# Sorting edge records: the loads of ids move from SyncE's queue to ScalarE's, a group further ahead

**Profiler page.** The page is one execution under the profiler, slowest core; times in us unless marked ns, Lnnn a source line. Parts: engine busy times, 40 slices in busy tenths (PEclk is TensorE's granted clock), DMA queues, the critical chain, the costliest instruction groups (busy, mean ns, idle before and its releaser), DMA issues. The chain is left out here.

```text
span 23048.5 us, 371307 instructions
## 1 busy us (share of the span) xinstructions
PE 12864.9 (56%) x76034; PEld 9943.0 (43%) x76035; DVE 8520.6 (37%) x33126; ACT 3852.9 (17%) x9613; POOL 9828.0 (43%) x10418
## 2 busy tenths in 40 slices
PE   3444443444444444445555556777777777777773
PEld 2222223333333333335555544555555555555552
DVE  4333343332333333335545544333333333333333
ACT  0000001111111111100000002233333333333331
POOL 2444444444444444444444420344444444444440
PEclk9655556666666666667777778677677777777775
DMA  6222222222222222234444430111111131111131
GB/s 231 35 35 35 37 42 56 69 68 68 68 69 68 69 68 68 68 84 113 114 113 114 114 73 15 43 44 44 45 44 45 44 44 45 45 45 45 44 44 30
DMA packets 3234314, 1465.86 MB, mean 64 GB/s; under 512 B 2388398, under 2 KB 3029362, under 8 KB 3233775
## 3 DMA queue, kind: packets, MB, share of 16 engines
q1 hardware_dynamic: 2794486, 548.09, 12.8%
q0 software_dynamic: 386304, 796.93, 12.7%
q10 hardware_dynamic: 53492, 120.52, 1.5%
HBM read 1108.06 MB, written 467.75 MB: 68 GB/s over the span
## 5 line engine op out<-in xcount | busy, mean ns | idle before, releaser
L1522 POOL DMA_INDIRECT ring<-q_rows,small x3556 | 3369.8, 948 | 4597.3 <-ACT ring L1616 3609.8
L1562 PE MATMUL bank<-w,ring 64*128 64x129 f32 x7112 | 2334.8, 420 | 2074.4 <-DVE ring L1476 1183.7
L1562 PEld LDWEIGHTS bank<-w,ring 64*128 64x128 f32 x7112 | 1450.0, 254 | 2754.8 <-issue 1323.8
L876 PE MATMUL bank<-ident_b,ring 128*128 128x128 bf16 x3332 | 489.1, 298 | 3578.9 <-DVE ring L825 2241.1
L698 POOL DMA_INDIRECT ring<-in_x,small x1664 | 1572.5, 945 | 1926.7 <-DVE small L595 1276.3
L1080 POOL DMA_INDIRECT ring<-in_x,small x1664 | 1572.1, 945 | 1889.4 <-DVE small L1016 1244.4
L1475 DVE TENSOR_TENSOR ring<-bank,ring 128x256 f32<-128x256 f32 x1778 | 729.7, 419 | 4387.0 <-DMA edges_b<-ring,small 3651.7
L945 POOL DMA_INDIRECT edges_a<-ring,small x1664 | 1598.3, 961 | 1750.9 <-ACT ring L933 1300.5
L945 POOL DMA_INDIRECT edges_b<-ring,small x1664 | 1598.3, 961 | 1664.6 <-ACT ring L933 1212.7
L1100 PE MATMUL bank<-p,ring 128*128 128x129 f32 x8320 | 1482.8, 342 | 1463.7 <-issue 986.1
L1100 PEld LDWEIGHTS bank<-p,ring 128*128 128x128 f32 x8320 | 1387.3, 255 | 1505.3 <-issue 1505.2
(11 more groups left out here) (249 smaller groups left out, 23114.3 us busy)
## 6 DMA issues: line engine op xcount, KB each, us to landing
p<-edges_b SPq DMA_DIRECT2D x525, 262.0 KB
p<-edges_a SPq DMA_DIRECT2D x520, 262.0 KB
ring<-ids_by_dst SPq DMA_DIRECT2D x8360, 1.0 KB
ring<-bonds_by_dst SPq DMA_DIRECT2D x3328, 32.0 KB
bonds_by_dst<-in_bond ACTq DMA_DIRECT2D x5, 20625.0 KB
ring<-edges_a SPq DMA_DIRECT2D x1792, 33.0 KB
ring<-edges_b SPq DMA_DIRECT2D x1776, 33.0 KB
ring<-q_rows,small POOLq DMA_INDIRECT x3556
```

Source lines behind the costliest of these rows:

```text
L1522: pool.indirect_dma_start(out=gath[:, k, 0:D], out_offset=None, in_=c.q_dram, in_offset=bass.IndirectOffsetOnAxis(ap=gidx[g][:, k % HALF:k ...
L1562: nc.tensor.matmul(out, bond, c.weight(W_1C, D + 1, BOND), start=True, stop=False, skip_group_check=True)
```

**Old kernel.**

| what | before |
| --- | --- |
| time, median of 3 runs | 23,088.97 us (23,025.8 to 23,107.62) |
| the profiled execution, its time | 23,050.08 us |
| its span in the trace | 23,048.5 us |
| transposes of the sort (L876), first to last | 3,596.9 to 10,109.6 us |
| 7,000 to 8,000 us: GpSimd, TensorE, VectorE, ScalarE busy | 492.33, 430.77, 306.63, 150.71 us |
| granted TensorE clock in that stretch | 0.67 |
| DMA busy share in that stretch | 0.26 |

**Computes.**

```python
a_in = seg_mean(feat_in[src], dst, N)
a_out = seg_mean(feat_out[dst], src, N)
h = gru_cell(concat(a_in, a_out), h)          # then x = layernorm(x + h)
...
w = sigmoid(bond @ Wa + ba)
m = (relu(concat(x[src], x[dst], bond) @ W1 + b1) @ W2 + b2) * w
x = layernorm(x + x + segment_sum(m, src, N))
```

**Modification.** The eight loads of a group of ids go from SyncE's program to ScalarE's. ScalarE loads the ids of both groups of the first turn at the start, and in each group, ahead of the copies of its first quad, the ids of the same group of the next turn. Before, a group's ids were issued one group ahead. SyncE keeps the loads of bonds. At its end ScalarE waits for the ids loaded beyond the last turn.

```diff
-            def load_ids(i, g):
-                starts = slot_values(c, mybir.EngineType.SP, D_STARTS, i * RING + g * HALF, HALF)
-                sp.wait_ge(s_idf, i * 2 + (g + 1))
-                for k, start in zip(range(g * HALF, (g + 1) * HALF), starts):
-                    sp.dma_start(ids[:, k, :], c.ids_d[bass.ds(start, P), :]).then_inc(s_ids[k], 16)
...
-            load_ids(0, 0)
             for part in range(SPARTS):
...
                 with sp.Fori(part * (TURNS // SPARTS), (part + 1) * (TURNS // SPARTS)) as i:
-                    load_ids(i, 1)
                     load_bonds(i, 0)
-                    load_ids(i + 1, 0)
                     load_bonds(i, 1)
...
+            def load_ids(i, g):
+                starts = slot_values(c, mybir.EngineType.Activation, D_STARTS, i * RING + g * HALF, HALF)
+                act.wait_ge(s_idf, i * 2 + (g + 1))
+                for k, start in zip(range(g * HALF, (g + 1) * HALF), starts):
+                    act.dma_start(ids[:, k, :], c.ids_d[bass.ds(start, P), :]).then_inc(s_ids[k], 16)
+
+            for g in range(2):
+                load_ids(0, g)
             copy_hot(0, 0)
             with act.Fori(0, TURNS) as i:
                 for q in range(QUADS):
+                    if q % 2 == 0:
+                        load_ids(i + 1, q // 2)
                     copy_hot(i + (q + 1) // QUADS, (q + 1) % QUADS)
...
+            for k in range(RING):
+                act.wait_ge(s_ids[k], 16 * TURNS + 16)
```

**Effect.** The kernel now needs 4.4% less time.

| what | before | after |
| --- | --- | --- |
| time, median of 4 runs on one chip | 23,098.29 us (23,025.8 to 23,108.11) | 22,070.74 us (22,041.76 to 22,109.56) |
| ratio, 95% interval | | 0.9563 (0.9536 to 0.9589) |
| span of the profiled run | 23,048.5 us | 22,046.0 us |
| first to last scatter of the sort | 6,518 us | 5,485 us |
| that by 416 groups of eight slots | 15.67 us | 13.19 us |

The kernel got faster by 1,028 us, and the sort alone is shorter by 6,518 - 5,485 = 1,033 us: the whole gain lies there. The last five lines are worked out from the start times of scatters and DMA issues in the traces.

The account below looks back on a forecast made before the run. The prediction took SyncE's queue as the bound before and ScalarE after: 15.6 - 12.6 = 3.0 us, times 416 groups, about 1,250 us saved, 23,089 - 1,250 = 21,840 us, range 20,800 to 22,950.

Parts of the forecast that it names:

- The main cause: In the sort, SyncE's queue looks like the bound: its issues fill the whole 15.35 us period with no long gap.
- Nothing is loaded ahead: In the sort, the decode of ids starts about a microsecond after the last ids load was issued.
- Eight loads take 8 us on ScalarE as on SyncE: A sort group's ids loads, moved to ScalarE, take 8 us there if each costs the same as on SyncE.
- ScalarE becomes the bound, at 12.6 us a group: In the sort, ScalarE's ids, addresses and copies, issued in order, make 12.6 to 12.7 us, more than GpSimd's 9.9.
- The 1.4 us for addresses: Estimated time on ScalarE per sort group for the addresses of the ids loads: 1.4 us.
- The 3.2 us for the copies of two quads: ScalarE's copies in a sort group, issued after its ids loads: 8009.33 - 8006.09 = 3.2 us.
- If the ids issue on ScalarE as fast as bonds on SyncE, GpSimd bounds: Other case for the sort: GpSimd's 9.9 us a group bounds, and the time falls to about 20,750 us.
- The sum: Sort saving of 3.0 us a group times 416, about 1,250 us; the stages before and after do not change.

**Why the prediction was right in its direction and close in its size.**

**The main cause: right.** The prediction took SyncE's queue for the bound, because its issues followed one another for a whole group with no long gap. That is what the measured gain comes from. With the move to ScalarE's queue alone, the ids loaded no further ahead than before, the kernel ran at 0.9589 of the time before, as with the whole change (0.9563); with the ids loaded further ahead but left on SyncE it ran at 1.0129; with four more small loads a group on SyncE it took 23,579.45 us in its one run, where the kernel before took 22,909.55 us on the same chip. Before, SyncE issued a bond load a median of 23.7 us after the start of the scatter that frees its slot, and never less than 16 us after: it was late without waiting for anything. After the change these are 4.2 us, and now it waits for slots. A bond load is issued 22.3 us ahead of the scatter of its slot in place of 7.8 us, and ScalarE's 837.3 us of waiting for bonds in 1,000 us is gone. The Trainium skill, "DMA: Bandwidth & Descriptors", section "Issuing engines are not separate DMA queues", says that issuing from several engines only saves the sequencer's time to start a DMA. By that rule the trace agrees: the DMA engines were busy 0.26 of the stretch, and it was the sequencer's time that ran out. The Trainium skill calls that time usually small beside the DMA itself; here eight issues of 1 KB took 7.9 us of a group of 15.67 us and were part of the bound, so the measurement decides.

**"Nothing is loaded ahead": true and without weight.** VectorE's wait for ids was as long (283.0 us in 1,000 us) in the kernel that had the full gain with the queue alone changed as in the one before (280.2 us). It ran beside the true bound.

**Eight loads take 8 us on ScalarE as on SyncE: wrong.** This is the first term that failed. From first to eighth issue they took a median of 7.9 us on SyncE before, but on ScalarE 6.0 us in the changed kernel, and 3.5 us with the queue alone changed. The microsecond per load was no fixed price of a load of ids. Before, SyncE issued 95% of its ids, but 13% of its bonds, within 2 us after the start of a scatter, and eight bonds took 4.1 us. In the sort of the kernel before, of SyncE's register instructions and DMA issues begun within 2 us after the start of a scatter 2,549 of 11,295 took over 0.6 us, of those begun later 2 of 9,660. That is not the whole of it: with the queue alone changed ScalarE issued 84% of its ids in those 2 us, and still took 3.5 us for eight. Whether the engine or the place in the row of scatters makes the difference, no run separates.

**ScalarE becomes the bound, at 12.6 us a group: wrong.** The group came out at 13.19 us, near the forecast, but not for this reason, and that was luck. All three terms of the 12.6 us were too large. The loads measured 6.0 us in place of 8. The 1.4 us for addresses was an estimate with no row beside it; a load of eight addresses into registers took 0.55 us on ScalarE in the changed kernel. The 3.2 us for the copies of two quads held 0.90 us of waiting for bonds and 2.3 us of copies, as this row of the kernel before shows:

```profile
8008.16 0.20 ACT L931 COPY ring<-small 128x8 f32<-128x8 f32 x1 [0.90 <-DMA ring<-bonds_by_dst]
```

So ScalarE had time to spare: in the changed kernel it waited (250.6 + 68.9) / 76 = 4.2 us a group for semaphores of senders that the profile does not name. And with the queue alone changed its eight loads took 2.5 us less than with both parts, but a group stayed at 13.24 us. What filled the difference, some 3 us a group in which no scatter is issued, was not foreseen.

**If the ids issue on ScalarE as fast as bonds on SyncE, GpSimd bounds: wrong.** With the queue alone changed they did, at 3.5 us from first to eighth issue (eight bonds on SyncE before: 4.1 us), and the kernel took 22,002.58 us, not 20,750. (The prediction's own terms, (15.6 - 9.9) x 416, make 20,720.)

**The sum.** 3.0 us a group were forecast, 15.67 - 13.19 = 2.5 us came: 1,028 us saved in place of 1,250, 22,070.74 us in place of 21,840. The stages around the sort kept their length, as said.

**What stays open.** What holds the last 3 us. A group needs 8 x 1.265 = 10.1 us of scatters back to back, and took 13.2 us in the changed kernel and with the queue alone changed. The trace of the changed kernel shows where they go: 411 times, about once a group, VectorE begins to place a quad only a median of 7.8 us after the ranking matmul that it waits for has ended. That is 3.05 us after the start of the last scatter of a row, and 1.26 us later the next row starts, 4.31 us after that scatter in place of 1.265. Why the signal comes so late, no run shows. TensorE's lookups, too, stand still there (374.1 us in 1,000 us) until the group's scatters are over; with the queue alone changed they do not (35.3 us), and such late starts are 79, yet the group is as long. So neither alone is the answer. Giving half the loads back to SyncE (13.58 us a group) does not help here, since it filled SyncE's queue again.

**What to carry to other kernels.**

An engine that shows no busy time can be the bound: lay a queue's DMA issues end to end over one period, and if they fill it, count the issues before moving them earlier, since loading further ahead on a full queue gained nothing here. That the profile lists no wait of the queue is not enough: after the change it lists 83 us of SyncE's waits in the sort, though its pauses of over 0.9 us add up to 1,214 us. Compare each issue with the event that allows it instead; 23.7 us behind the scatter that frees the slot is a late queue, 4.2 us a waiting one. The price of an issue read in one place of the period need not hold in another, or on another engine; treat it as a range before carrying it over. A wait that ends on the operand one wants to prefetch (here 280 us in 1,000 us) can still be worth nothing. And an experiment that takes loads off one queue must not fill another: half of the loads given back to SyncE filled it again, and so the run could not tell what ScalarE's loads cost.

**What the runs showed of the hardware.**

While GpSimd's indirect DMAs run, single instructions of the sequencers of SyncE and ScalarE take some 0.7 us. The views by line of the kernel before show it on SyncE's queue: the ids of 8008.1 to 8016.1 us, issued under scatters, and the bonds of 8019 to 8022.4 us, issued with none (duration in ns, least/median/most; first and last start):

```profile
L788 SPq MOVE ring<-ids_by_dst x8: 3/12/700, 8007.8 to 8015.5; - x8
L788 SPq DMA_DIRECT2D ring<-ids_by_dst x7: 6/115/700, 8008.1 to 8014.7; - x7
...
L794 SPq DMA_DIRECT2D ring<-bonds_by_dst x8: 4/333/333, 8019.0 to 8022.2; - x8
...
L794 SPq MOVE ring<-bonds_by_dst x7: 3/29/29, 8019.1 to 8022.1; - x7
```

The loads of ids of the kernel after, on ScalarE's queue, in 6999.9 to 7006.3 us, and in 7012.6 to 7016.8 us at the start of a row of scatters:

```profile
L918 ACTq MOVE ring<-ids_by_dst x7: 6/29/728, 6999.9 to 7004.8; - x7
...
L918 ACTq MOVE ring<-ids_by_dst x8: 29/29/29, 7012.8 to 7016.3; - x8
L918 ACTq DMA_DIRECT2D ring<-ids_by_dst x8: 339/339/349, 7012.9 to 7016.4; - x8
```

A move between registers, 29 ns, can take 700 to 728 ns. In the kernel after, the first scatters of a row hardly did it: of SyncE's and ScalarE's register instructions and issues under the first three scatters in a row at most 4% took over 0.6 us, under the sixth 68%. In the kernel before, on SyncE, it was 22% under the second already. What in a scatter causes it, no run shows.
